# Padding the bias table of an attention's query and key projection from 32 to 128 partitions

**Profile.** One profiled execution on the slowest core, in us unless ns is written; L12 is line 12 of the kernel. 1 busy time (PEld: TensorE's weight loads), 2 busy tenths in 40 slices (PEclk: granted clock), 3 DMA queues, 4 the chain that ended last, 5 costly groups with the idle time before them and its releaser, 6 DMA issues. The chain is left out here.

```text
span 2588.4 us, 42995 instructions
## 1 busy us (share of the span) xinstructions
PE 2362.7 (91%) x14510; PEld 2077.6 (80%) x14510; DVE 1765.3 (68%) x3691; ACT 1268.2 (49%) x2924; POOL 817.4 (32%) x1047
## 2 busy tenths in 40 slices
PE   6999979999999969999597699999999999998696
PEld 5888768888998968888486588888888887887485
DVE  5455446888887874554686677767767776776785
ACT  3233246767676742322342455555555555554442
POOL 2000013222222310000135355545545554553244
PEclk8999888999998979999799899999999999999798
DMA  7000010000000030000200200000000000000100
GB/s 215 1 1 0 5 55 11 0 11 0 10 0 1 0 105 1 1 0 1 65 1 1 75 1 0 0 1 0 0 0 1 0 0 0 1 0 8 42 1 33
DMA packets 40112, 41.77 MB, mean 16 GB/s; under 512 B 11010, under 2 KB 37396, under 8 KB 39444
## 3 DMA queue, kind: packets, MB, share of 16 engines
q1 hardware_dynamic: 40020, 40.60, 5.2%
HBM read 34.83 MB, written 2.10 MB: 14 GB/s over the span
## 5 line engine op out<-in xcount | busy, mean ns | idle before, releaser
L1876 DVE TENSOR_TENSOR mha_part<-mha_raw,mha_sin 128x256 f32<-128x256 f32 x256 | 158.6, 622 | 143.3 <-ACT mha_raw L1799 143.3
L1799 ACT ACTIVATE mha_raw<-bank 128x384 f32<-128x384 f32 x256 | 125.5, 491 | 239.2 <-PE bank L1715 176.7
L525 ACT ACTIVATE moe_silu<-bank 128x512 f32<-128x512 f32 x112 | 67.1, 599 | 342.4 <-PE bank L60 342.4
L553 DVE TENSOR_TENSOR moe_h<-moe_silu,bank 128x512 f32<-128x512 f32 x112 | 77.0, 687 | 219.9 <-ACT moe_silu L525 219.3
L1855 POOL TENSOR_TENSOR mha_raw<-mha_raw,mha_cos 128x256 f32<-128x256 f32 x256 | 190.1, 742 | 103.8 <-DVE mha_part L1876 103.8
L1857 POOL TENSOR_TENSOR mha_raw<-mha_raw,mha_part 128x256 f32<-128x256 f32 x256 | 199.0, 777 | 20.1
L58 PE MATMUL bank<-mha_wqkv_hi,mha_xT_hi 128*128 (+1 forms) x512 | 195.2, 381 | 2.3 <-DVE mha_xT_lo L254 1.6
L1860 POOL TENSOR_TENSOR mha_v_lo<-mha_raw,mha_v_hi 128x512 fp32r<-128x512 f32 x64 | 82.3, 1286 | 317.7 <-ACT mha_v_hi L1804 317.7
L60 PE MATMUL bank<-mha_wqkv_hi,mha_xT_lo 128*128 (+1 forms) x512 | 173.7, 339 | 0.0
L59 PE MATMUL bank<-mha_wqkv_lo,mha_xT_hi 128*128 (+1 forms) x512 | 173.3, 339 | 0.0
L1442 POOL TENSOR_TENSOR mla_q_sin<-mla_q,mla_sin 128x128 f32<-128x128 f32 x128 | 56.1, 459 | 360.1 <-ACT mla_q L1370 360.1
(11 more groups left out here) (338 smaller groups left out, 8194.3 us busy)
## 6 DMA issues: line engine op xcount, KB each, us to landing
moe_nat_g<-in_L_ffn_exp_wg SPq DMA_DIRECT2D x2, 1408.0 KB, 11.5
moe_nat_u<-in_L_ffn_exp_wu SPq DMA_DIRECT2D x2, 1408.0 KB, 7.3
moe_nat_d<-in_L_ffn_exp_wd SPq DMA_DIRECT2D x4, 704.0 KB, 8.3
mla_batch<-mla_down SPq DMA_DIRECT2D x4, 640.0 KB, 3.2
x<-in_L_attn_hidden_states SPq DMA_DIRECT2D x1, 2048.0 KB, 8.3
mla_nat_o<-in_L_attn_w_o SPq DMA_DIRECT2D x1, 2048.0 KB, 9.8
ffn_nat_g<-in_L_ffn_w_gate SPq DMA_DIRECT2D x2, 1024.0 KB, 5.0
ffn_nat_u<-in_L_ffn_w_up SPq DMA_DIRECT2D x2, 1024.0 KB, 7.1
```

The lines of the kernel that those rows point to most:

```text
L1799: act.activation(raw[:, t, :], t_bank[t][:, 0:W3], ACT.Copy).then_inc(s_raw, 1)
L1876: dve.tensor_tensor(four(part[:, t, :]), four(raw[:, t, 0:QK])[:, :, ::-1, :], table, ALU.mult).then_inc(s_sin, 1)
```

**Starting point.**

| what | value |
|---|---|
| time, median of 3 executions | 2596.07 us (2591.99 to 2596.5) |
| profiled execution: span from the first to the last instruction | 2588.4 us |
| mean granted TensorE clock | 0.950 |
| TensorE matmuls busy | 2362.7 us (91%) |
| VectorE busy | 1765.3 us (68%) |
| ScalarE busy | 1268.2 us (49%) |
| GpSimd busy | 817.4 us (32%) |

**Computes.**

```python
def _L1_attn_ref(h, wq, bq, wk, bk, wv, bv, wo, bo, ln_g, ln_b):
    # 16 heads of 128, model width 256
    residual = h
    x = (h - mu) * rsqrt(var + EPS) * ln_g + ln_b
    q = (x @ wq.T + bq).reshape(b, s, 16, 128)
    k = (x @ wk.T + bk).reshape(b, s, 16, 128)
    v = (x @ wv.T + bv).reshape(b, s, 16, 128)
    q, k = rope(q), rope(k)
    attn = softmax(causal(einsum('bihd,bjhd->bhij', q, k) * 128 ** -0.5))
    o = einsum('bhij,bjhd->bihd', attn, v).reshape(b, s, 2048)
    return o @ wo.T + bo + residual
```

**Change tried.** The tables `bqk` and `head_is` and the weights `chosen` get 128 partitions instead of 32. GpSimd fills all of `bqk` with zeros once, and VectorE waits for that before it writes the 32 rows of biases; `head_is` is zero beyond its 32 rows. The bias matmul then takes 128 rows of weights and of data, 96 of them zero, and its sum is the same.

```diff
--- before.py
+++ after.py
@@ -1574,8 +1574,8 @@
         SPLIT = H - AHEAD
         wo = [sb("wo_hi", [P, SPLIT, D], F32R), sb("wo_lo", [P, SPLIT, D], F32R)]
         wo_last = sb("wo_last", [P, AHEAD, D])
-        bqk = sb("bqk", [2 * H, QK], F32R)
-        head_is, chosen = sb("head_is", [2 * H, H + 1]), sb("chosen", [2 * H, P], F32R)
+        bqk = sb("bqk", [P, QK], F32R)
+        head_is, chosen = sb("head_is", [P, H + 1]), sb("chosen", [P, P], F32R)
         bv = sb("bv", [P, H])
         bo = sb("bo", [2, D], F32R)
         ln_g, ln_b = sb("ln_g", [P, KD]), sb("ln_b", [P, KD])
@@ -1589,7 +1589,7 @@
             rows, bo_rows, is_hi = tb("rows", [2 * H, QK]), tb("bo_rows", [2, D]), tb("is_hi", [2 * H, 2])
             s_load = {m: nc.alloc_semaphore(f"{name}_loaded_{m}") for m in parts}
             s_rest = nc.alloc_semaphore(name + "_loaded_rest")
-            s_row, s_made, s_shaped = (nc.alloc_semaphore(f"{name}_{n}") for n in ("rows", "made", "shaped"))
+            s_row, s_made, s_shaped, s_zeroed = (nc.alloc_semaphore(f"{name}_{n}") for n in ("rows", "made", "shaped", "zeroed"))
             groups = []
             for i, m in enumerate("qkv"):
                 for k in range(KD):
@@ -1629,6 +1629,7 @@
                 def _(pool):
                     ln.pool(pool)
                     pool.memset(head_is[:], 0.0).then_inc(s_made, 1)
+                    pool.memset(bqk[:].bitcast(F32), 0.0).then_inc(s_zeroed, 1)
                     pool.memset(is_hi[:], 1.0).then_inc(s_made, 1)
                     pool.wait_ge(s_made, 2)
 
@@ -1640,7 +1641,7 @@
                     for n, off in enumerate((0, H, -H)):
                         if n:
                             pool.wait_ge(s_shaped, n + 2)
-                        pool.affine_select(out=head_is[:], in_=head_is[:], compare_op=ALU.not_equal, fill=1.0, base=-off,
+                        pool.affine_select(out=head_is[0:2 * H, :], in_=head_is[0:2 * H, :], compare_op=ALU.not_equal, fill=1.0, base=-off,
                                            pattern=[[-1, H + 1]], channel_multiplier=1).then_inc(s_shaped, 1)
                     ln.pool_again(pool)
 
@@ -1662,16 +1663,17 @@
                     ln.dve_again(dve)
                     dve.wait_ge(s_rest, 16 * 11)
                     dve.wait_ge(s_shaped, 2)
-
-                    for n, (dst, src, first, second) in enumerate(((bqk, rows, is_hi[:, 0:1], is_hi[:, 1:2]),
-                                                                   (bo, bo_rows, c.ident[0:2, 0:1], c.ident[0:2, 1:2]))):
-                        dve.tensor_copy(dst[:], src[:]).then_inc(s_row, 1)
+                    dve.wait_ge(s_zeroed, 1)
+
+                    for n, (dst, src, first, second) in enumerate(((bqk[0:2 * H], rows, is_hi[:, 0:1], is_hi[:, 1:2]),
+                                                                   (bo[:], bo_rows, c.ident[0:2, 0:1], c.ident[0:2, 1:2]))):
+                        dve.tensor_copy(dst, src[:]).then_inc(s_row, 1)
                         dve.wait_ge(s_row, n * 3 + 1)
-                        dve.tensor_tensor(src[:], src[:], dst[:].bitcast(F32), ALU.subtract).then_inc(s_row, 1)
+                        dve.tensor_tensor(src[:], src[:], dst.bitcast(F32), ALU.subtract).then_inc(s_row, 1)
                         dve.wait_ge(s_row, n * 3 + 2)
                         dve.tensor_scalar(src[:], src[:], second, None, ALU.mult).then_inc(s_row, 1)
                         dve.wait_ge(s_row, n * 3 + 3)
-                        dve.scalar_tensor_tensor(out=dst[:], in0=dst[:].bitcast(F32), scalar=first, in1=src[:],
+                        dve.scalar_tensor_tensor(out=dst, in0=dst.bitcast(F32), scalar=first, in1=src[:],
                                                  op0=ALU.mult, op1=ALU.add)
                     turn.dve(dve, per)
 
@@ -1845,7 +1847,7 @@
             def _(pool):
                 def choose(h):
 
-                    pool.tensor_copy(chosen[:], head_is[:, bass.ds(h, 1)].broadcast_to([2 * H, P])).then_inc(s_chosen, 1)
+                    pool.tensor_copy(chosen[:], head_is[:, bass.ds(h, 1)].broadcast_to([P, P])).then_inc(s_chosen, 1)
 
                 def rope(n, h, u):
 
```

**Forecast.** TensorE was taken to bind in the second attention. At most 256 x 0.40 = 102 us saved, less about a tenth for VectorE, nothing added for padding: a saving near 94 us, so 2502 us, range 2486 to 2532.

**Effect.** Run time went down by 3.4%.

The kernel with the change takes 2503.98 us (median of 4, 2498.54 to 2510.01) beside 2594.03 us (2590.9 to 2596.5) for the kernel before in the same comparison. The ratio is 0.9659, 95% interval 0.9639 to 0.9679: about 90 us faster.

The account below looks back on a forecast made before the run.

Parts of the forecast that it names:

- The reading of the break: Around the bias matmul in the second attention: three starts take 0.86 us, pipelined 0.46 us, so 0.40 us goes into draining and refilling.
- The bound: Over 256 bias matmuls of the second attention: padding to 128*128 saves at most 256 x 0.40 = 102 us.
- the deduction from it: About a tenth taken off the 102 us, since not all need come through, leaving a saving near 94 us.
- VectorE holding TensorE: Second attention: with VectorE's share up from 74% to about 83%, its rope, softmax and subtractions may now and then hold TensorE.
- The price of the padding: GpSimd: one memset of 256 elements per partition during weight preparation, copies of unchanged length on more partitions; nothing added.
- The way to no gain: At the bias matmul: break comes from its semaphore and accumulation end, and stays; time near 2596 us; "same" given 0.04.

**Why the prediction was right.**

**The cause.** The kernel gained about 90 us (2594.03 to 2503.98 us) because the bias matmul no longer breaks the pipeline of TensorE: on 32 rows between matmuls of 128 rows, the three steps around it took 0.86 us from start to start; on 128 rows they take 0.46 us. The trace shows the break in the loading of weights. On 32 rows the load started only with the bias matmul itself (2007.70), and so did the load of the matmul behind it (2008.01); on 128 rows each load starts 0.11 to 0.17 us ahead of its matmul. That happened 256 times on an engine that has no idle time inside a batch, before (164.00 of 164 us busy late in the second attention) or after (160.00 of 160 us). With the tables padded but the matmul put back on their first 32 rows, the 0.86 us and the old time came back (2588.1 us, beside 2589.91 us for the kernel before). Matmuls on 64 rows gave 0.86 us and 2594.01 us; on 96 rows 0.47 us and 2505.53 us. So it is neither the padded tables nor the number of idle rows: a matmul on 32 or 64 rows breaks, one on 96 or 128 doesn't. Row counts between 64 and 96 were not tested. The page "TensorEngine Tiling (Array Packing)" of the Trainium skill says, in the section "Tiling Modes", that a change of tiling mode drains TensorE, and lists splits by 64 and by 32 rows. The traces agree: 32 and 64 rows break, 96 and 128 don't, and two 32-row matmuls in a row lose 0.39 us together where a single one loses 0.40 us. They record the rows in use and not a tiling mode, so that the break is this drain is likely but not shown.

**The reading of the break, right in what it priced.** The prediction took the step from the matmul ahead of the bias to the second one behind it, 0.86 us, against 0.46 us at the pipelined steps of its neighbours. After the change that step measured 0.46 us. That the bias matmul did not overlap at all was too strong: by the recorded durations it started 0.07 us before the one ahead ended (2007.70 against 2007.43 + 0.34 = 2007.77), though these ends are modelled. The busy share could not have shown this: the engine counted as busy all through the stretch before too, since the first matmul behind a break is recorded as longer (0.44 us in place of 0.34 us). The steps from start to start show it, and the idle mark of about 0.25 us in front of the weight load of each 32-row matmul, put down to issue (no wait that the profile shows).

**The bound, right; the deduction from it, right in size, only partly in its cause.** The bound was 256 x 0.40 = 102 us; about a tenth was taken off for VectorE holding TensorE now and then, and 94 us forecast. The second attention gave 87.4 us. Of the 15 us missing, 5.4 us are inside the batches, where TensorE does not wait at all: a head fell from 13.74 to 12.25 us, 1.49 us in place of 1.60 us. More than half of that lies at the fourth bias matmul of a head, which saved 0.34 us where the other three saved 0.39 to 0.40 us (median starts over the 44 heads of equal length). Behind it stand not matmuls of the projection but 128-column transposes of the probabilities, and the second step behind it fell only from 0.16 to 0.11 us, where the others fell by 0.11 us. The prediction priced all four alike.

About 9 us are missing at the start of the attention (2.0 us) and at the three changes of batch (7.2 us). At the changes TensorE's idle time grew by 3.7 us; its waits for VectorE's low halves of the probabilities, which grew from 13.3 to 15.9 us over the attention, are the largest part of it. The granted clock, for which the prediction had no term, accounts by estimate for most of what is left. Over the first three heads it was 0.92 before and 0.86 after: by these shares some 5.9 and 9.6 us went at the lower of its two levels, 1.2 GHz or half of full speed, and the difference costs about 1.8 us by estimate. It fell once more there after the change, behind a wait of 1.5 us that ended at 1486.13. At the third change of batch it was 0.97 before and 0.94 after, about 1.7 us by the same estimate. With the matmul on 96 rows, as fast as on 128, the two stretches showed 0.86 and 0.97, so the fall at the third change need not come from the faster stream. The 12 heads at the changes also save 0.11 us less each, as inside a batch, which makes 1.3 us.

So VectorE holding TensorE, for which the whole deduction stood, shows in about 2.6 of the 15 us, and that the size came near is partly luck. VectorE, at 81% where 83% was forecast, held nothing up inside a batch.

**The price of the padding: nothing, as forecast, but not for the reason given.** The zero fill took 0.31 us of GpSimd while weights were being prepared. The copies of the one-hot choice were to keep their length. The first did (0.29 us on 128 partitions, 0.28 us on 32 before), but the median rose from 0.28 to 0.49 us, and GpSimd was busy for 844.3 us in place of 817.4 us. The width alone does not do that: with the padded tables and the matmul on their first 32 rows the median was 0.29 us. What lengthens the copies in the faster stream was not tested. The waits view shows no wait of TensorE for them.

**The way to no gain, out.** The prediction's strongest way to no gain was a break that comes from the matmul's semaphore or from the end of its accumulation and not from its 32 rows. Such a break would have stayed; the padded matmul still has both and overlaps.

**What to carry to other kernels.**

A small matmul on 32 or 64 rows in a stream of full ones costs far more than its columns: here 0.86 - 2 x 0.17 = 0.52 us of the stream, of which 0.40 us was the two borders. Pad its operands with zero rows, here to 96 or 128 partitions, where TensorE binds and the copies are free, or put several such matmuls side by side so that they share the two borders. Look for it in starts on the timeline and in the form column of the rows (32*128 beside 128*128), not in the busy share.

**What the runs showed of the hardware that was not expected.**

A border loses its time twice: about 0.10 us ahead of the first matmul behind it, whose weights are loaded only as it starts, and as much ahead of the second, whose load follows 0.10 to 0.11 us behind that start. With two 32-row matmuls in a row the second started 0.22 us after the first, where 0.12 us had been expected. In front of the 128-column transposes the second loss was only 0.05 us. The prediction left open how many rows it takes: 64 rows cost as much as 32 (0.86 us for the three steps), while 96 rows cost nothing (0.47 us).
